# A four-layer graph network on one core: the scatter of sources by rank moves from the third node pass to the second, and one table is stored in rows of 2 KB

## Chip, cores and metric

The kernel runs on one core of one Trainium2 chip. The metric is the device time of one execution in microseconds; lower is better. Engines are called PE (matmul), DVE (vector), ACT (scalar), POOL (GpSimd) and SP (sync, which here only issues DMAs). A DMA is issued by an engine into a queue and carried out by 16 DMA engines that the queues share.

## The reference, cut to what matters

Four layers of layer norm, ReLU, a graph layer and a residual add, on 50,000 nodes of 256 features and 50,000 edges. The third layer is the one that the change is about:

```python
h = jnp.maximum(_layernorm(x, axis=-1), 0.0)          # before each of the four layers
x = x + _L1_gnn_ref(h, src, dst, edge_weight, w_nbr, w_own, bias)   # node pass 1
h = jnp.maximum(_layernorm(x, axis=-1), 0.0)
# _L2_gnn_ref(feature = h, ...):                                     # node pass 2
proj_s = feature @ W_s.T
proj_t = feature @ W_t.T
z = proj_s[src] + proj_t[dst]
e = (jnp.where(z >= 0, z, 0.2 * z) @ W_attn.T)[:, 0]
e_exp = jnp.exp(e - jax.ops.segment_max(e, src, num_segments=n)[src])
alpha = e_exp / jax.ops.segment_sum(e_exp, src, num_segments=n)[src]
agg = jax.ops.segment_sum(feature[src] * alpha[:, None], dst, num_segments=n)
x = x + agg @ W_fc.T + b_fc
```

The softmax of this layer runs over edges with one source, so the edges' source numbers are also needed in an order sorted by source. That order is a scatter: edge number e writes its source to row `pos[e]` of a table, `src_sorted`, where `pos` (the rank of the edge by source) has been known since the first layer.

## The kernel before

**Stages.** The program goes through its stages one after the other, with a barrier between them: a node pass of layer 0, the softmax and merge of layer 0, node pass 1, merge 1, node pass 2, `score_sources`, softmax and merge 2, node pass 3 and its merge. A node pass (`node_pass`, from L1736) works on 392 tiles of 128 nodes. Four tiles make a group, so there are 98 groups, and each buffer that a group uses exists four times (the "sides"): group H uses side H mod 4.

**What sets the order.** Each engine has its own instruction list, written by `pipeline` (L1015): a list of stages with lags. At step c an engine runs, in the order of the list, the stage with lag l for group c - l. Engines meet through counted semaphores only, and an engine that waits lets nothing behind it pass.

**Node pass 1.** Per group, SP loads `mixed` and `x` (512 KB each, L1808 and L1822) and stores two tables, `h1` and `own1`. ACT squares `mixed`. POOL takes the root of the sums (`root`, L2063, lag 0). DVE clamps it (L1877, lag 2), runs eight small steps on it (`ball`, L1887 to L1894), joins `xc` (L1952, both inputs in SBUF), takes statistics (L1939, L1973, L1976, lag 3); POOL makes `inv_std` of them (`deviation`, L2041, lag 3); DVE normalizes (L1997, lag 5). PE turns a tile with two transposes (L2106) and multiplies (L2128). DVE adds `own` (L1988).

**Node pass 2.** Per group, SP loads `x` (L1819) and stores four parts: `pair<-node_out` (half rows of the table `pair2`, 1 KB each at a pitch of 2 KB), `to_dst<-node_out` (rows of 1 KB), `own<-node_biased` (4 KB per partition) and `pair<-node_xn` (the other halves of the rows of `pair2`). DVE's `average` for group c begins with `xc` (L1908) and `biased` (L1909), and L1908 waits until all four stores of group c - 4, which had the same side, have landed. `normalize` (L1933) for group c stands in DVE's list behind `average` of group c + 1. PE turns the first tile of group c + 1 ahead of its products for the last tile of group c, so these last products wait for `normalize` of the next group. ACT copies the products into `out` (L2180), and SP stores a group when its last copy is made (L1843). POOL makes `inv_std` and then, in `keys`, copies four columns of `pos` and of the sources (L2049, L2050), waits for both copies, and issues four indirect DMAs (L2054), each of which writes 128 values of 4 bytes to `src_sorted`. The table `src_sorted` is first read after `score_sources`.

**After it.** `score_sources` gathers rows of `pair2` (2 KB) and `to_dst` (1 KB) by indirect DMAs that POOL issues (L2293, L2295) while DVE makes one-hot tiles (L2313, L2315).

## Time and profile before

| | us |
|---|---|
| median of three runs | 7792.8 (7792.51 to 7794.23) |
| the profiled execution | 7779.12 |
| its span | 7777.4 |
| node pass 1 in it | about 2150 to 3005 |
| node pass 2 in it | about 3618 to 4480 |
| PE busy / DVE / ACT / POOL | 5839.5 / 5209.4 / 3315.6 / 3876.2 |

A row of a list of groups gives line, engine, operation, output and inputs, the count, busy time, the mean of one in ns, and the idle time of the engine just before them with what ended it. A row of a timeline gives start, duration, engine, line and, in brackets, the idle time ahead of it and what ended that. "SPq" rows are DMA issues. A row of a DMA window gives packets, MB and the share of the time of the 16 DMA engines in that window.

### The profile page before, as it was taken

The page shows a single profiled execution, that of the slowest core. Times are in us where ns is not written, and L with a number is a line of the kernel's source. Part 1 is how long each engine was busy: PE and PEld are TensorE (multiplying, and loading weights), DVE is VectorE, ACT ScalarE, POOL GpSimd, SP SyncE. Part 2 cuts the span into 40 slices and gives each one's busy share as a digit, 9 for nine tenths or more (in the row PEclk, how much of TensorE's full clock was granted, in tenths as well). Part 3 has the DMA queues.
Part 4 walks back from the last instruction along what each step waited for, and adds up shares of the span by engine and source line. Part 5 has one row for each costly group of instructions (what it writes and reads, how often), then busy time and mean ns, then how long its engine had stood idle before and what let it go on. Part 6 is the DMA issues. An engine that isn't in the chain of part 4 may idle for free. (4 is left out here: it accounts for less than half of the span.)

```text
span 7777.4 us, 155361 instructions
## 1 busy us (share of the span) xinstructions
PE 5839.5 (75%) x23114; PEld 3656.9 (47%) x23115; DVE 5209.4 (67%) x18189; ACT 3315.6 (43%) x9563; POOL 3876.2 (50%) x4972
## 2 busy tenths in 40 slices
PE   4997999847779997677999967777686779400477
PEld 3774344336634443554444445555335668300365
DVE  5999777745579995455666656666784569533765
ACT  1993355205545552344444445454222557300155
POOL 1556777700022224766766677777460013577443
PEclk7999999979999998999999989999899999755799
DMA  2664333559867775787999866666208978422177
GB/s 59 211 211 129 101 104 103 170 164 337 307 213 247 249 248 196 248 309 259 308 305 306 290 196 205 204 204 202 63 7 280 339 252 228 130 54 55 50 234 249
DMA packets 970395, 1560.51 MB, mean 201 GB/s; under 512 B 125352, under 2 KB 736925, under 8 KB 970246
## 3 DMA queue, kind: packets, MB, share of 16 engines
q1 hardware_dynamic: 654502, 860.68, 33.7%
q10 hardware_dynamic: 188000, 410.91, 15.2%
q0 software_dynamic: 127744, 287.44, 13.5%
q14 instruction: 118, 0.97, 0.0%
q8 instruction: 31, 0.51, 0.0%
HBM read 861.17 MB, written 697.48 MB: 200 GB/s over the span
## 5 line engine op out<-in xcount | busy, mean ns | idle before, releaser
L2128 PE MATMUL node_p_out<-w,node_h_t 128*128 128x512 f32 (+2 forms) x6272 | 2176.8, 470 | 13.1 <-ACT node_h_t L2164 12.3
L1434 PE MATMUL merge_banks<-merge_rows,merge_mask 128*128 x6264 | 1537.5, 401 | 538.5 <-SPq L1365 139.8
L1434 PEld LDWEIGHTS merge_banks<-merge_rows,merge_mask 128*128 128x128 f32 x6264 | 1204.8, 198 | 871.2 <-issue 710.5
L1416 DVE TENSOR_SCALAR merge_mask<-ramp,dst_at,soft_at_step 128x128 f32<-128x128 f32 x2349 | 822.9, 353 | 778.0 <-PE merge_banks L1434 623.9
L2128 PEld LDWEIGHTS node_p_out<-w,node_h_t 128*128 128x128 f32 x6272 | 1013.9, 191 | 452.8 <-issue 396.9
L2041 POOL TENSOR_TENSOR node_inv_std<-node_var,node_minus_half 128x4 f32<-128x4 f32 x392 | 434.1, 1107 | 1428.9 <-DVE node_var L1926 857.4
L1498 ACT COPY merge_total<-merge_banks 128x512 f32<-128x512 f32 x784 | 458.1, 584 | 1097.0 <-PE merge_banks L1434 1014.4
L2106 PE MATMUL node_p_turn<-ident,node_xn 128*128 128x128 f32 x3136 | 620.6, 280 | 219.0 <-DVE node_xn L1933 116.4
L2106 PEld LDWEIGHTS node_p_turn<-ident,node_xn 128*128 128x128 f32 x3136 | 404.6, 141 | 768.2 <-issue 476.3
L2164 ACT ACTIVATE node_h_t<-node_p_turn 128x256 f32<-128x256 f32 x1568 | 601.3, 383 | 229.3 <-PE node_p_turn L2106 223.6
L1485 ACT COPY merge_banks<-merge_held 128x512 f32<-128x512 f32 x784 | 461.4, 589 | 228.2 <-PE merge_banks L1424 114.9
L2054 POOL DMA_INDIRECT src_sorted<-node_key,node_key_at x392 | 439.4, 1121 | 182.2 <-issue 95.5
L1580 POOL DMA_INDIRECT merge_rows<-h,merge_take_i x408 | 389.9, 956 | 147.8 <-issue 104.8
L2063 POOL TENSOR_TENSOR node_small<-node_small,node_half 128x4 f32<-128x4 f32 x98 | 105.2, 1074 | 712.1 <-ACT node_junk L2143 712.1
L2368 PE MATMUL score_p_h<-w,score_h_t 128*128 128x256 f32 x1568 | 453.0, 416 | 0.1
L2295 POOL DMA_INDIRECT score_b<-to_dst,score_take_b x392 | 375.4, 958 | 119.4 <-issue 119.4
L2293 POOL DMA_INDIRECT score_a<-pair,score_take_a x392 | 377.9, 964 | 104.9 <-issue 90.1
L2505 POOL DMA_INDIRECT score_a<-h,score_take_a x392 | 375.8, 959 | 106.3 <-issue 66.0
L1414 DVE TENSOR_SCALAR merge_mask<-ramp,dst_at 128x128 f32<-128x128 f32 x783 | 295.8, 401 | 180.9 <-PE merge_banks L1434 128.2
L2180 ACT COPY node_out<-node_p_out 128x512 f32<-128x512 f32 x392 | 229.4, 585 | 433.4 <-PE node_p_out L2128 430.2
L2689 PE MATMUL head_rows_p<-ident,head_rows_cols 128*128 128x128 f32 x16 | 3.6, 420 | 524.3 <-DVE head_rows_cols L2677 524.3
L1571 POOL TENSOR_TENSOR merge_rows<-soft_messages,soft_head_scores 128x256 f32 x408 | 236.8, 611 | 284.7 <-PE merge_banks L1434 195.6
(564 smaller groups left out, 11073.3 us busy)
## 6 DMA issues: line engine op xcount, KB each, us to landing
merge_held<-own ACTq DMA_DIRECT2D x196, 512.0 KB, 6.0
x<-merge_total ACTq DMA_DIRECT2D x196, 512.0 KB, 4.3
node_x<-x SPq DMA_DIRECT2D x196, 512.0 KB, 6.1
node_x<-in_x SPq DMA_DIRECT2D x194, 512.0 KB
merge_rows<-h_by_edge SPq DMA_DIRECT2D x408, 128.0 KB, 4.2
merge_rows<-by_edge SPq DMA_DIRECT2D x408, 128.0 KB, 3.7
h<-node_rows_h SPq DMA_DIRECT2D x98, 516.0 KB, 4.2
h_by_edge<-rank_src_of_src SPq DMA_DIRECT2D x49, 1024.0 KB, 4.6
```

Source lines behind the costliest of these rows:

```text
L1416: ins = nc.vector.tensor_scalar(mask[j][:], k.ramp[:, 0:P], columns(k.dst_at, s), columns(weight, s), ALU.is_equal, ALU.mult)
L1434: nc.tensor.matmul(banks[:, bass.ds(nc.s_assert_within(at[2 * j + 1], 0, (BANKS - 1) * 512, skip_runtime_bounds_check_because=small), D)], ...
L1485: nc.scalar.copy(two_banks(q, g), held[q.held][:, g:g + 2, :]).then_inc(seeded, 2)
L1498: nc.scalar.copy(total[q.total][:, g:g + 2, :], two_banks(q, g)).then_inc(kept, 2)
L1580: nc.gpsimd.indirect_dma_start(rows[:, (j + n) * D:(j + n + 1) * D], None, table, bass.IndirectOffsetOnAxis(take_i[:, j + n:j + n + 1], 0) ...
L2041: nc.gpsimd.tensor_tensor(inv_std[q.h][:], var[q.h][:], minus_half[:], ALU.pow).then_inc(std_made, 1)
L2054: nc.gpsimd.indirect_dma_start(k.src_sorted, bass.IndirectOffsetOnAxis(key_at[:, g:g + 1], 0), key[:, g:g + 1], None, bounds_check=k.NP - ...
L2106: ins = nc.tensor.transpose(p_turn[g % 2][:, c * P:(c + 1) * P], xn[q.h][:, g, c * P:(c + 1) * P], k.ident[:])
L2128: ins = nc.tensor.matmul(p_out[w][g % banks][:, 0:n], h_t[g][:, c * P:(c + 1) * P], matrix[:, c, :], start=c == 0, stop=c == 1)
L2164: nc.scalar.activation(h_t[g][:], p_turn[g % 2][:, 0:D], ACT.Relu).then_inc(rectified, 1)
L2293: nc.gpsimd.indirect_dma_start(a[m][:], None, table_src, bass.IndirectOffsetOnAxis(take_a[:, m:m + 1], 0)).then_inc(got[j // LAG], 16)
L2368: ins = nc.tensor.matmul(p_h[:, 0:D], h_t[j % RING][:, c * P:(c + 1) * P], k.w2[:, c, 2 * D:3 * D], start=c == 0, stop=c == 1)
```

## The change

POOL's stage `keys` moves from node pass 2 to node pass 1, behind `root` in the list. In node pass 2 the normalized tile is written into the output buffer, between the two products, so that `pair2` is stored by one DMA in whole rows of 2 KB. `out` becomes [P, G, 3, D]: source product, normalized tile, destination product. ACT's copy writes the first and third part, DVE's normalize the middle one. The stores become three: `pair`, `to_dst`, `own`. Which buffers are waited for is unchanged.

```diff
-    xn = both("xn", [P, G, D])
+    xn = both("xn", [P, G, D]) if layer != 2 else None
-    out = both("out", {..., 2: [P, 2, G, D], ...}[layer])
+    out = both("out", {..., 2: [P, G, 3, D], ...}[layer])
+    def normal(side, g):
+        return out[side][:, g, 1, :] if layer == 2 else xn[side][:, g, :]
...
-                    parts = [out[q.h][:, n] for n in range(2)] + [biased[q.h][:], xn[q.h][:]]
+                    parts = [out[q.h][:, :, 0:2, :].rearrange("p g n f -> p g (n f)"), out[q.h][:, :, 2, :], biased[q.h][:]]
...
-                    ins = nc.vector.tensor_scalar(xn[q.h][:, g, :], source[q.h][:, g, :], moments[q.h][:, g, 0:1],
+                    ins = nc.vector.tensor_scalar(normal(q.h, g), source[q.h][:, g, :], moments[q.h][:, g, 0:1],
...
-                1: [(join_lag, deviation), (0, root)],
-                2: [(0, deviation), (0, keys)],
+                1: [(join_lag, deviation), (0, root), (0, keys)],
...
-                        nc.scalar.copy(out[q.h][:, 0:2, g, :], p_out[0][g % banks][:].rearrange("p (n f) -> p n f", n=2)
+                        nc.scalar.copy(out[q.h][:, g, 0::2, :], p_out[0][g % banks][:].rearrange("p (n f) -> p n f", n=2)
...
-        node_pass(nc, k, 2, x2, tables=(pair2[:, 0:D], to_dst, own2, pair2[:, D:2 * D]))
+        node_pass(nc, k, 2, x2, tables=(pair2, to_dst, own2))
```

POOL at the end of node pass 1, before (`node_inv_std` is `deviation`, `node_small_4` is `root`):

```order
L2041 TENSOR_TENSOR node_inv_std<-node_var,node_minus_half 128x4
L2063 TENSOR_TENSOR node_small_4<-node_small_2,node_half 128x4
L2041 TENSOR_TENSOR node_inv_std<-node_var,node_minus_half 128x4
L2063 TENSOR_TENSOR node_small_4<-node_small_2,node_half 128x4
L2041 TENSOR_TENSOR node_inv_std<-node_var,node_minus_half 128x4 x3
```

Two short steps per group stand there. POOL at the same place, after (lines are five higher; `node_key_at` and `node_key` are the copies of `keys`):

```order
L2046 TENSOR_TENSOR node_inv_std<-node_var,node_minus_half 128x4
L2068 TENSOR_TENSOR node_small_4<-node_small_2,node_half 128x4
L2054 COPY node_key_at<-pos_i 128x4
L2055 COPY node_key<-fields 128x4
L2059 DMA src_sorted<-node_key,node_key_at 50176x1 x4
L2046 TENSOR_TENSOR node_inv_std<-node_var,node_minus_half 128x4
L2068 TENSOR_TENSOR node_small_4<-node_small_2,node_half 128x4
L2054 COPY node_key_at<-pos_i 128x4
L2055 COPY node_key<-fields 128x4
L2059 DMA src_sorted<-node_key,node_key_at 50176x1 x4
L2046 TENSOR_TENSOR node_inv_std<-node_var,node_minus_half 128x4 x3
```

Two copies and four indirect DMAs now stand between `root` of one group and the two short steps of the next.

SP in node pass 2, before (one load and the stores of one group, then the next load):

```order
L1819 DMA node_x<-x 128x1024
L1855 DMA pair<-node_out 128x4x256
L1855 DMA to_dst<-node_out 128x4x256
L1851 DMA own<-node_biased 128x1024
L1855 DMA pair<-node_xn 128x4x256
L1819 DMA node_x<-x 128x1024
```

SP at the same place, after:

```order
L1824 DMA node_x<-x 128x1024
L1860 DMA pair<-node_out 128x4x512
L1860 DMA to_dst<-node_out 128x4x256
L1856 DMA own<-node_biased 128x1024
L1824 DMA node_x<-x 128x1024
```

The second store of half rows is gone, and `own` is now the last store ahead of the next load.

## Rows read from the trace of the kernel before

**Rows 1.** Node pass 1, 2200 to 2900 us: groups of DVE and POOL.

```profile
L1952 DVE SCALAR_TENSOR_TENSOR node_xc<-node_mixed,node_small,node_x 128x256 f32<-128x256 f32 x330 | 157.6, 478 | 2.9
...
L1997 DVE TENSOR_SCALAR node_xn<-node_xc,node_moments,node_inv_std 128x256 f32<-128x256 f32 x330 | 132.5, 402 | 0.9
...
L2063 POOL TENSOR_TENSOR node_small<-node_small,node_half 128x4 f32<-128x4 f32 x83 | 89.5, 1078 | 149.3 <-ACT node_junk L2143 149.3
L2041 POOL TENSOR_TENSOR node_inv_std<-node_var,node_minus_half 128x4 f32<-128x4 f32 x83 | 83.7, 1008 | 381.3 <-DVE node_var L1976 381.3
```

**Rows 2.** Node pass 2, 3700 to 4400 us: groups of PE, POOL and DVE.

```profile
L2106 PE MATMUL node_p_turn<-ident,node_xn 128*128 128x128 f32 x654 | 127.4, 277 | 54.1 <-DVE node_xn L1933 54.1
...
L1908 DVE TENSOR_TENSOR node_xc<-node_x,own_bias 128x1024 f32<-128x1024 f32 x82 | 100.6, 1227 | 219.9 <-DMA pair<-node_xn 219.9
...
L2054 POOL DMA_INDIRECT src_sorted<-node_key,node_key_at x330 | 368.1, 1115 | 153.7 <-issue 80.6 <-POOL node_key L2050 73.1
L2041 POOL TENSOR_TENSOR node_inv_std<-node_var,node_minus_half 128x4 f32<-128x4 f32 x82 | 94.5, 1153 | 59.5 <-DVE node_var L1926 59.3
```

**Rows 3.** Timeline of node pass 2: one turn of the loop through the stores.

```profile
3804.98 0.37 SPq L1855 DMA_DIRECT2D pair<-node_out  x1
...
3813.07 1.22 DVE L1908 TENSOR_TENSOR node_xc<-node_x,own_bias 128x1024 f32<-128x1024 f32 x1 [3.84 <-DMA pair<-node_xn]
...
3817.92 1.38 DVE L1933 TENSOR_SCALAR node_xn<-node_xc,node_moments,node_inv_std 128x256 f32<-128x256 f32 x4 [0.44 <-issue]
3819.43 0.43 PE L2106 MATMUL node_p_turn<-ident,node_xn 128*128 128x128 f32 x2 [1.75 <-DVE node_xn L1933]
...
3821.68 0.58 ACT L2180 COPY node_out<-node_p_out 128x512 f32<-128x512 f32 x1 [1.31 <-PE node_p_out L2128]
3822.49 0.37 SPq L1855 DMA_DIRECT2D pair<-node_out  x1
...
3839.34 0.37 SPq L1855 DMA_DIRECT2D pair<-node_out  x1
```

**Rows 4.** DMA queue q1 in 3806.5 to 3808.5 us: stores of 1 KB rows.

```profile
q1 hardware_dynamic: 749, 0.75, 107.2%
```

**Rows 5.** The same in 3809 to 3810 us: the store of 4 KB rows.

```profile
q1 hardware_dynamic: 98, 0.39, 99.1%
```

**Rows 6.** The same in 4411.1 to 4412.1 us: `pair<-node_xn`, a load behind it.

```profile
q1 hardware_dynamic: 192, 0.20, 95.0%
```

**Rows 7.** The same in 4434.6 to 4435.6 us: `pair<-node_xn`, no load behind it.

```profile
q1 hardware_dynamic: 330, 0.33, 101.4%
```

**Rows 8.** POOL's queue q0 in node pass 2, 3700 to 4400 us.

```profile
q0 software_dynamic: 10560, 0.19, 1.1%
```

**Rows 9.** Timeline of POOL in node pass 2: one group's `deviation` and `keys`.

```profile
3825.31 1.06 POOL L2041 TENSOR_TENSOR node_inv_std<-node_var,node_minus_half 128x4 f32<-128x4 f32 x1 [0.16 <-DVE node_var L1926]
3826.33 0.18 POOL L2049 COPY node_key_at<-pos_i 128x4 int32 x1
...
3831.43 1.08 POOL L2054 DMA_INDIRECT src_sorted<-node_key,node_key_at  x1 [0.30 <-issue]
```

**Rows 10.** `score_sources`: L2313 over the run (min/median/max), then groups, 4500 to 5300 us.

```profile
L2313 DVE TENSOR_SCALAR score_at_low<-ramp,score_low x392: 275/278/524, 4499.4 to 5507.3; 128x128 f32<-128x128 f32 x196
...
L2313 DVE TENSOR_SCALAR score_at_low<-ramp,score_low 128x128 f32<-128x128 f32 x308 | 94.3, 306 | 0.3 <-issue 0.2
...
L2293 POOL DMA_INDIRECT score_a<-pair,score_take_a x311 | 299.8, 964 | 83.0 <-issue 71.0 <-POOL score_take_b L2271 11.1 <-PE score_p_turn L2359 0.9
```

**Rows 11.** Timeline at the start of node pass 1.

```profile
2158.23 1.04 POOL L2063 TENSOR_TENSOR node_small<-node_small,node_half 128x4 f32<-128x4 f32 x1 [538.11 <-ACT node_junk L2143]
...
2171.26 1.01 POOL L2063 TENSOR_TENSOR node_small<-node_small,node_half 128x4 f32<-128x4 f32 x1
...
2175.53 0.16 DVE L1877 TENSOR_SCALAR node_small<-node_small 128x4 f32<-128x4 f32 x1
...
2209.49 0.17 DVE L1877 TENSOR_SCALAR node_small<-node_small 128x4 f32<-128x4 f32 x1
```

More of the change, by code:

```diff
@@ L1767, in node_pass @@
         xc, biased = both("xc", [P, G, D]), both("biased", [P, G, D])
+    if layer == 1:
         key_at, key = ph.sb("key_at", [P, S * G], I32), ph.sb("key", [P, S * G])
         keyed, key_put = ph.sem("keyed"), ph.sem_per_slot("key_put", S)
-    if layer == 1:
         own = both("own", [P, G, D])
-    xn = both("xn", [P, G, D])
+    xn = both("xn", [P, G, D]) if layer != 2 else None
     stats, moments = both("stats", [P, G, 6]), both("moments", [P, G, 2])
@@ L1776, in node_pass @@
     h_t = [ph.sb(f"h_t{n}", [P, D]) for n in range(G)]
-    out = both("out", {0: [P, 1, G, D + 3], 1: [P, 1, G, D], 2: [P, 2, G, D], 3: [P, 1, G, P + 8]}[layer])
+    out = both("out", {0: [P, 1, G, D + 3], 1: [P, 1, G, D], 2: [P, G, 3, D], 3: [P, 1, G, P + 8]}[layer])
     junk = [ph.sb(f"junk{n}", [P, D]) for n in range(2)]
+    def normal(side, g):
+        return out[side][:, g, 1, :] if layer == 2 else xn[side][:, g, :]
     p_turn = [ph.ps(f"p_turn{n}", [P, 512]) for n in range(2)]
@@ L1996, in normalize_tile @@
                         dve.wait_ge(turned, G * q.last)
-                ins = nc.vector.tensor_scalar(xn[q.h][:, g, :], source[q.h][:, g, :], moments[q.h][:, g, 0:1],
+                ins = nc.vector.tensor_scalar(normal(q.h, g), source[q.h][:, g, :], moments[q.h][:, g, 0:1],
                                               inv_std[q.h][:, g:g + 1], ALU.subtract, ALU.mult)
@@ L2086, in _ @@
                 0: [(0, deviation), (after_lag, size)],
-                1: [(join_lag, deviation), (0, root)],
-                2: [(0, deviation), (0, keys)],
+                1: [(join_lag, deviation), (0, root), (0, keys)],
             }.get(layer, [(0, deviation)]))
-            if layer == 2:
+            if layer == 1:
                 for h in range(S):
@@ L2105, in turn @@
                 for c in range(2):
-                    ins = nc.tensor.transpose(p_turn[g % 2][:, c * P:(c + 1) * P], xn[q.h][:, g, c * P:(c + 1) * P],
+                    ins = nc.tensor.transpose(p_turn[g % 2][:, c * P:(c + 1) * P], normal(q.h, g)[:, c * P:(c + 1) * P],
                                               k.ident[:])
```

## The prediction

> **What bounds the kernel now.** The change touches two stages and nothing else, so I read these two, first by their groups, then by timelines.
>
> In node pass 1 the reader should look at the idle column of DVE: its heavy instructions wait for nobody, 2.9 and 0.9 us in 700 us [rows 1]. DVE is the bound there. 83 groups pass in these 700 us, so a group takes 8.43 us. POOL has two short steps per group of 1.08 and 1.01 us and waits the rest of the time [rows 1].
>
> In node pass 2, 82 groups pass in 700 us, 8.54 us each. PE waits 54.1 us for the normalized tile, DVE waits 219.9 us for the last store, and POOL waits 59.5 us and is thus nearly full [rows 2]. The timeline shows the loop behind PE's wait: stores are issued at 3804.98, the last lands when L1908 starts at 3813.07, normalize runs from 3817.92, PE's transpose comes at 3819.43, the last copy starts at 3821.68 and the next-but-one group is stored at 3822.49; the turn after that ends at 3839.34 [rows 3]. Two turns cover four groups in 34.36 us, 8.59 us a group, which is the pace of the stage. About 8 us of each turn are the landing of the stores. The groups between follow PE, so the loop spans two groups, and **a microsecond off the landing is half a microsecond per group**. The most to be had is PE's wait: 54.1 / 82 = 0.66 us a group, 65 us over 98 groups.
>
> **Node pass 2: stores.** What is the landing made of? Rows of 1 KB pass at 16 x 2.0 us x 1.072 / 749 = 45.8 ns a packet [rows 4], those of 4 KB at 16 x 1.0 x 0.991 / 98 = 161.8 ns [rows 5]. That is 38.7 ns per KB and 7.1 ns for the packet itself. Joining 512 pairs of 1 KB into 2 KB saves 512 x 7.1 / 16 = 0.23 us per group. The bytes are the same. The SP issue that goes is worth nothing: the DMA engines are busy behind it.
>
> **Node pass 2: scatter.** Its packets take 1.1% of 700 us of the DMA engines [rows 8], 0.09 us per group. POOL's time in this stage is worth nothing more, since what POOL makes (`inv_std`) is used a step later. Together the landing shortens by 0.32 us, a group by 0.16 us, the stage by 98 x 0.16 = **15.7 us**.
>
> What isn't known is the last store of a burst. With a load of `x` queued behind, `pair<-node_xn` passes at 16 x 0.95 / 192 = 79 ns a packet [rows 6]; without one, at 16 x 1.014 / 330 = 49 ns [rows 7]. So 30 ns a packet are lost to the load that is queued behind, on 192 packets at least (0.36 us) and on all 512 at most (0.96 us). After the change `own` with its 4 KB rows stands in that place. If it loses as much per byte, nothing changes; if it loses nothing, another 0.18 to 0.48 us a group go, 18 to 47 us; if the load reaches further ahead into larger packets and costs twice as much, 18 us come back and the gain is gone. I take the same loss per byte, since it is the one that a row shows.
>
> The normalized tile and the product are written with the same counts of elements to a buffer of another shape, ACT's copy in two pieces as before; I price this at nothing. The copy's 0.58 us [rows 3] lie beside PE's tile time, and a tenth more would stay there.
>
> **Node pass 1: POOL's time.** The four DMAs and two copies take from 3826.33 to 3832.51, 6.18 us, in one instance [rows 9]. On average POOL needed 8.54 - 59.5 / 82 = 7.81 us in pass 2 for `deviation` and `keys`. With `root` that is 7.81 + 1.08 = **8.89 us** in pass 1, more than DVE's 8.43. But the indirect DMAs of pass 2 are stretched: 1115 ns against 964 in `score_sources` [rows 2, 10]. Without the stretch, 8.89 - 4 x 0.151 = **8.29 us**. The stretch comes beside DVE's long adds with two inputs in SBUF, 1227 ns each [rows 2]. Pass 1 has such instructions too, the joins, 157.6 us against 2 x 100.6 in as many microseconds [rows 1, 2]. In that proportion the stretch would be 0.47 us and POOL at 8.76; if waits also shrink with the length (478 against 1227 ns), 0.18 and 8.47. So POOL comes out at 8.5 to 8.8, just about the pace of DVE, having had 6 us to spare.
>
> **Node pass 1: DVE beside the scatter.** In `score_sources` a scalar instruction of DVE takes 278 ns in the median, 306 in the mean and 524 at most, beside 622 indirect DMAs in 800 us [rows 10]. 28 ns on average, then, and up to 246. Pass 1 gets 392 in some 843 us, 0.6 of that density: 17 ns. DVE has nine scalar instructions per group (four of L1997, five on small tiles), so 0.15 us a group are added on the engine that is the bound, 8.58 us. Ends: 0, if none falls in the window, and 4 x 0.246 = 0.98 us if each indirect DMA catches one.
>
> DVE at 8.58 and POOL at 8.5 to 8.8 in one chain: I take 8.65 us a group, 0.22 more, 98 x 0.22 = **21.6 us**. Behind POOL's scatter stands `deviation`, which normalize needs only two steps later, and `root` of the next group, which L1877 needs two steps later. In the middle of the stage both have time.
>
> At its start they have not. The first four roots came at 2158.23 to 2171.26 and DVE's clamp of the fourth at 2175.53 [rows 11]. Three times 1.04 + 6.18 us, then `deviation` and `root`, puts the fourth root's end at 2181.9: 6.4 us late. Four groups later, at 8.3 us each, the clamp would be at 2215.1 against 2209.49 [rows 11]. So **6 us** are lost at the start, once.
>
> DMA time is no cost in pass 1: 0.09 us a group on engines that DVE doesn't wait for [rows 1].
>
> **Sum.** 6 + 21.6 - 15.7 = +11.9 us. The profiled execution would go from 7779.1 to 7791.0 us. It lies 13.7 us under the median of 7792.8, which the prediction is made against, so **7804.7 us**.
>
> **The rivals.**
>
> (a) *Faster: the last store is free again.* `own` in 4 KB packets isn't held up by the load behind it. For: nothing held up the same store in the middle of the burst [rows 5]. Against: in the middle no load stood behind it. The stage gains 15.7 + 18 to 47 us, pass 1 costs about 15: near -32 us, 7761.
>
> (b) *Slower: POOL takes over as the bound of pass 1.* The scatter's stretch stays as in pass 2, POOL needs 8.89 us and DVE waits for `root` in every group. For: the joins are spread over the whole group. Against: they are short. Cost 98 x 0.46 + 6 = 51 us, less 15.7: 7828. It decides from 8.58 us on, where DVE alone would stand. DVE caught by every indirect DMA (0.98 us a group) would give 7792.8 + 96 + 6 - 15.7 = 7879 as the far end.
>
> (c) *No change.* The loop keeps its length, for the load reaches further ahead, and POOL stays hidden in pass 1: +6 + 15 - 0, or with less lock +6: 7799 to 7814.
>
> (d) *A full lock.* A scalar instruction of DVE that starts during an indirect DMA waits until its end. At 392 x 0.964 us in 843 us, 45% of them would wait 0.48 us on average, 0.22 us on nine instructions, 1.9 us a group, +190 us: 7983. The mean of 306 ns against 278 speaks against it, as by this rule it would be some 600 [rows 10]. The Trainium skill, SBUF — State Buffer, "Who interferes with whom", says that VectorE in a 2-port mode and GpSimd lock each other out of a shared port pair for the whole instruction; by it the change would be this slow, and the trace shows only a short part of it.
>
> **How the numbers follow.** The forecast's own range is about 0 to +25 us. Chances: forecast 0.50 (0.32 of it within 0.2%, 0.18 above), (a) 0.20, (b) 0.20, (c) 0.07, (d) 0.03. 0.2%, or 15.6 us, is about what a measurement of this kernel can tell from no change. Faster 0.20; within 0.2% 0.32 + 0.07 = 0.39; slower 0.18 + 0.20 + 0.03 = 0.41. For 8 in 10 the range leaves out the lower half of (a), the far end of (b) and (d): 7765 to 7845.
>
> **What would show it.** In pass 1: the pace of a group (8.65 forecast; 8.43 if all is hidden; 8.9 for (b)), idle time of DVE's L1877 in front of it "<- POOL" (none in the loop by the forecast, 0.3 us a group for (b)), the mean of the nine scalar instructions (17 ns more), the first transpose of PE some 6 us later. In pass 2: L1908 starts 7.6 to 7.7 us after the first store's issue instead of 8.0; the pace is near 8.4; packets of 2 KB near 84 ns; the last microsecond of `own` shows whether the load behind it slows it. The prediction is wrong if the loop in pass 2 isn't what sets its pace, or if DVE in pass 1 has slack that no idle time shows.

## The result

The changed kernel takes **7815.1 us** in the median (7806.3 to 7824.2), the kernel before, run beside it, 7792.4 (7780.7 to 7805.1). The ratio is 1.0031, 95% interval 1.0022 to 1.0040: slower by 0.3%, 22.7 us. The forecast was 7805 with a range of 7765 to 7845.

By stages, in the two profiled executions (span 7777.4 before, 7818.5 after; they lie 41.1 us apart, since the one before was 13.3 us under its median and the other 5.1 over):

| stage | before, us | after, us | difference | forecast |
|---|---|---|---|---|
| node pass 1 | 863.4 | 883.4 | +19.9 | +27.6 |
| node pass 2 | 866.2 | 866.8 | +0.6 | -15.7 |
| `score_sources` | 1029.1 | 1035.5 | +6.4 | 0 |
| merge of layer 2 | 519.9 | 526.5 | +6.6 | 0 |

The last two rows are not the change's: their code is the same, and in the profiles of the twelve runs below they lie between -2 and +3 us (`score_sources`) and between -6 and +4 us (that merge), whatever part of the change is in. What is left is a loss in node pass 1, as forecast but smaller, and a gain in node pass 2 that didn't come. The loss is clear of the spread: in the profiles below node pass 1 takes 879.5 to 883.4 us with the whole scatter in it, and 859.7 to 864.0 with none or half of it.

**Node pass 1.** Groups of DVE and POOL in the changed kernel, 2200 to 2900 us. They answer to [rows 1]; lines are five higher.

```profile
L1957 DVE SCALAR_TENSOR_TENSOR node_xc<-node_mixed,node_small,node_x 128x256 f32<-128x256 f32 x326 | 155.9, 478 | 2.9
...
L2002 DVE TENSOR_SCALAR node_xn<-node_xc,node_moments,node_inv_std 128x256 f32<-128x256 f32 x325 | 132.8, 409 | 0.8
...
L1894 DVE TENSOR_SCALAR node_small<-node_small 128x4 f32<-128x4 f32 x82 | 17.6, 214 | 2.8
L1882 DVE TENSOR_SCALAR node_small<-node_small 128x4 f32<-128x4 f32 x81 | 16.5, 203 | 16.0 <-issue 13.4
L1895 DVE TENSOR_SCALAR node_small<-node_small 128x4 f32<-128x4 f32 x82 | 15.8, 192 | 0.0
L1897 DVE TENSOR_SCALAR node_small<-node_small 128x4 f32<-128x4 f32 x82 | 15.5, 189 | 2.8
...
L2059 POOL DMA_INDIRECT src_sorted<-node_key,node_key_at x328 | 335.9, 1024 | 151.1 <-issue 75.5 <-POOL node_key L2055 71.6 <-DVE node_var L1981 3.7
L2046 POOL TENSOR_TENSOR node_inv_std<-node_var,node_minus_half 128x4 f32<-128x4 f32 x82 | 87.9, 1072 | 1.1
L2068 POOL TENSOR_TENSOR node_small<-node_small,node_half 128x4 f32<-128x4 f32 x82 | 87.6, 1068 | 10.1 <-ACT node_junk L2147 9.6
```

The counterparts of L1897, L1894 and L1895 before, in the same stretch:

```profile
L1892 DVE TENSOR_SCALAR node_small<-node_small 128x4 f32<-128x4 f32 x83 | 14.1, 170 | 2.9
...
L1889 DVE TENSOR_SCALAR node_small<-node_small 128x4 f32<-128x4 f32 x83 | 14.1, 170 | 2.9
...
L1890 DVE TENSOR_SCALAR node_small<-node_small 128x4 f32<-128x4 f32 x83 | 13.5, 162 | 0.0
```

POOL has lost its idle time: the 149.3 and 381.3 us ahead of `root` and `deviation` [rows 1] are 10.1 and 1.1. DVE still never waits for POOL. But some of its small steps take longer in the mean: the clamp (L1882) and L1894 203 and 214 ns where they took 170, L1895 192 where it took 162, L1897 189 where it took 170.

The first and last start of the clamp (98 groups), after and before, tell the pace:

```profile
L1882 DVE TENSOR_SCALAR node_small<-node_small x98: 170/170/432, 2166.7 to 2999.1; 128x4 f32<-128x4 f32 x98
```

```profile
L1877 DVE TENSOR_SCALAR node_small<-node_small x98: 161/170/177, 2159.3 to 2972.0; 128x4 f32<-128x4 f32 x98
```

832.4 us against 812.7, 19.7 more: all of the stage's loss lies between these starts. The median is still 170 ns, but the longest is 432.

The timeline shows when a step is held. Two indirect DMAs of the changed kernel with a clamp beside them:

```profile
2275.41 0.97 POOL L2059 DMA_INDIRECT src_sorted<-node_key,node_key_at  x1 [0.30 <-issue]
2276.01 0.36 DVE L1882 TENSOR_SCALAR node_small<-node_small 128x4 f32<-128x4 f32 x1 [0.40 <-issue]
...
2293.32 0.97 POOL L2059 DMA_INDIRECT src_sorted<-node_key,node_key_at  x1 [0.30 <-issue]
...
2293.58 0.17 DVE L1882 TENSOR_SCALAR node_small<-node_small 128x4 f32<-128x4 f32 x1
```

The first clamp starts 0.60 us into the DMA and ends with it, at 2276.37; the second starts 0.26 us into it and isn't held. Counted over 2200 to 2900 us for L1882 and L1894: of 48 that start in the first 0.5 us of an indirect DMA none is held, of 46 that start 0.5 to 0.8 us into one 39 are, and each of these ends with the DMA (within 0.04 us).

**Node pass 2.** Groups of the changed kernel, 3740 to 4440 us, then a turn of its loop, then three windows of queue q1: 3851.0 to 3852.5 us (rows of 2 KB), 3855.4 to 3856.4 (`own`, a load behind it), 4490.4 to 4490.9 (`own`, none behind it).

```profile
L2110 PE MATMUL node_p_turn<-ident,node_out 128*128 128x128 f32 x652 | 127.1, 277 | 57.5 <-DVE node_out L1938 57.5
L1913 DVE TENSOR_TENSOR node_xc<-node_x,own_bias 128x1024 f32<-128x1024 f32 x81 | 99.3, 1226 | 219.2 <-DMA own<-node_biased 219.2
L2046 POOL TENSOR_TENSOR node_inv_std<-node_var,node_minus_half 128x4 f32<-128x4 f32 x82 | 98.9, 1206 | 605.4 <-DVE node_var L1931 605.4
```

```profile
3832.11 0.38 SPq L1860 DMA_DIRECT2D pair<-node_out  x1
...
3840.16 1.23 DVE L1913 TENSOR_TENSOR node_xc<-node_x,own_bias 128x1024 f32<-128x1024 f32 x1 [3.46 <-DMA own<-node_biased]
...
3849.60 0.38 SPq L1860 DMA_DIRECT2D pair<-node_out  x1
```

```profile
q1 hardware_dynamic: 272, 0.56, 102.8%
...
q1 hardware_dynamic: 54, 0.22, 100.1%
...
q1 hardware_dynamic: 48, 0.20, 98.7%
```

The waits of PE and DVE are those of [rows 2] (POOL, without the scatter, waits 605.4 us for DVE's variance where it waited 59.3), and the landing is 3840.16 - 3832.11 = 8.05 us, as in [rows 3]. A packet of 2 KB takes 16 x 1.5 x 1.028 / 272 = 90.7 ns here where some 84 were forecast. `own` as the last store passes at 16 x 1.0 x 1.001 / 54 = 297 ns a packet with a load behind it and at 16 x 0.5 x 0.987 / 48 = 165 without.

### The profile page after: what moved, and what is told of

Its sections match the earlier page's. It is cut to its first block and busy times, and to the rows that moved or that the text cites. A ratio compares the mean times of both kernels' runs of the same rounds, so it can differ in the third digit from the quotient of the medians.

```text
span 7818.5 us, 155082 instructions
## 1 busy us (share of the span) xinstructions
PE 5844.5 (75%) x23114; PEld 3655.7 (47%) x23115; DVE 5220.9 (67%) x18189; ACT 3317.0 (42%) x9563; POOL 3861.7 (49%) x4972
## 5 line engine op out<-in xcount | busy, mean ns | idle before, releaser
L2110 PE MATMUL node_p_turn<-ident,node_xn 128*128 128x128 f32 x2352 | 466.9, 280 | 148.2 <-DVE node_xn L2002 111.0
L2110 PEld LDWEIGHTS node_p_turn<-ident,node_xn 128*128 128x128 f32 x2352 | 297.9, 141 | 475.2 <-issue 202.0
L2059 POOL DMA_INDIRECT src_sorted<-node_key,node_key_at x392 | 402.0, 1025 | 179.8 <-issue 89.5
L2343 DVE TENSOR_TENSOR score_z<-score_p_a,score_b 128x256 f32<-128x256 f32 x392 | 165.2, 422 | 321.6 <-ACT score_p_a L2433 304.4
```

The lines of the kernel that those rows point to most:

```text
L2059: nc.gpsimd.indirect_dma_start(k.src_sorted, bass.IndirectOffsetOnAxis(key_at[:, g:g + 1], 0), key[:, g:g + 1], None, bounds_check=k.NP - ...
L2110: ins = nc.tensor.transpose(p_turn[g % 2][:, c * P:(c + 1) * P], normal(q.h, g)[:, c * P:(c + 1) * P], k.ident[:])
```

## Experiments

In the tables, the landing is the median time from the issue of the first store to DVE's first add in node pass 2 over some 70 bursts. Where that add no longer waits for the stores there is none. Before it is 7.92 us, after 8.03. (The expectations count it from a slightly earlier edge of the issue, 0.15 us longer.)

### First four: the parts, and the last store

**e1_scatter_only.** In the kernel before (the scatter's two tiles move with it):

```diff
+    if layer == 1:
         key_at, key = ph.sb("key_at", [P, S * G], I32), ph.sb("key", [P, S * G])
...
-                1: [(join_lag, deviation), (0, root)],
-                2: [(0, deviation), (0, keys)],
+                1: [(join_lag, deviation), (0, root), (0, keys)],
```

> The kernel before with the scatter alone moved to node pass 1; the stores of node pass 2 stay four, with 1 KB rows. Theory: node pass 1 bears the whole loss of the change, +20 us (10 at its start, 0.12 us a group in its middle), and node pass 2 gets little back from it, at most 0.09 us of DMA time on a landing, so 0 to -5 us. Total 15 to 20 us over the kernel before. Rival: the scatter's packets are what held node pass 2 up, and it gets 10 us or more shorter; then the 2 KB rows cost something. Total +10 or less.

**e2_rows_only.** In the changed kernel (the two tiles move back as well):

```diff
-    if layer == 1:
         key_at, key = ph.sb("key_at", [P, S * G], I32), ph.sb("key", [P, S * G])
...
-                1: [(join_lag, deviation), (0, root), (0, keys)],
+                1: [(join_lag, deviation), (0, root)],
+                2: [(0, deviation), (0, keys)],
```

> The changed kernel with the scatter back in node pass 2; only the 2 KB rows are left of the change. Theory: joining the rows saves 0.59 us of the stores, but own as the last store loses more to the load behind it (0.79 us a burst rather than 0.52), so the landing stays at 8.0 us and the kernel within 5 us of the one before. Node pass 1 as before, 863 us. Rival: the joined rows are a gain by themselves and the scatter's move ate it: 10 to 16 us faster than before.

**e3_own_not_last.** In the changed kernel:

```diff
-                    parts = [out[q.h][:, :, 0:2, :]..., out[q.h][:, :, 2, :], biased[q.h][:]]
+                    parts = [out[q.h][:, :, 0:2, :]..., biased[q.h][:], out[q.h][:, :, 2, :]]
...
-        node_pass(nc, k, 2, x2, tables=(pair2, to_dst, own2))
+        node_pass(nc, k, 2, x2, tables=(pair2, own2, to_dst))
```

> The changed kernel with the order of the three stores of node pass 2 as pair, own, to_dst: the last one ahead of the next load has rows of 1 KB again, not of 4 KB. Theory: the load slows a 1 KB store by about 0.5 us (as pair<-node_xn before) and own in the middle passes at 160 ns a packet; the landing shortens from 8.0 to 7.7 us, node pass 2 by 10 to 15 us, total about 7803 where the changed kernel has 7815. Rival: it is not the last store's size; the landing stays at 8.0 us and the time at 7815.

**e4_load_late.** In the changed kernel SP no longer loads `x` in node pass 2; POOL does, ahead of `deviation`, which gets a lag of 3:

```diff
+            def load_late(q):
+                if not q.new:
+                    pool.wait_ge(bias_in, q.last)
+                if not (isinstance(q.H, int) and q.H <= store_lag):
+                    ahead = (q.h + 1) % S
+                    pool.wait_ge(t_put[ahead], 16 * n_put * (q.i if ahead == 0 else q.i - 1))
...
+                nc.gpsimd.dma_start(x[q.h][:]..., turned_group(x_in, q.H)).then_inc(x_got[q.h], 16)
...
+                2: [(0, load_late), (3, deviation)],
```

> The changed kernel with the load of x in node pass 2 taken off SP's queue: POOL issues it once the stores that it stood behind have landed. Theory: own then passes at 160 ns a packet throughout, the landing is 7.2 us instead of 8.0, a group of node pass 2 takes 0.4 us less, 39 us in all: 7776. Rival: something else sets the pace (PE, the bytes), or the load slows the next burst by as much as it slowed this one: within 10 us of 7815.

The kernel before took 7781.1 us beside these.

| kernel | us | ratio (95%) | node pass 1 | node pass 2 | landing |
|---|---|---|---|---|---|
| e1_scatter_only | 7805.1 | 1.0029 (1.0019 to 1.0040) | 879.5 | 868.2 | 8.03 |
| e2_rows_only | 7766.1 | 0.9977 (0.9967 to 0.9988) | 860.1 | 855.7 | 7.71 |
| e3_own_not_last | 7795.5 | 1.0020 (1.0010 to 1.0029) | 880.6 | 862.0 | 7.92 |
| e4_load_late | 7857.6 | 1.0096 (1.0079 to 1.0112) | 881.5 | 920.3 | 9.14 |

e1 loses 24 us where 15 to 20 were expected, and the theories of e2 and e4 fell. The joined rows by themselves **are** a gain, 15 us by the medians, 10.5 of them in node pass 2 of the profile, and the rival of e2 holds. The landing there is 0.2 us shorter, though `own` is the last store there too. So the last store by itself is not what ate the gain; putting another last (e3) brings 0.1 us on the landing and 5 us on the stage, half of the least expected. And the load can't be had for nothing elsewhere: issued by POOL after the landing (e4) it goes out at about the time of the next burst, in the median 0.6 us behind the issue of that burst's first store, and runs beside it.

DMA issues (count, KB each, median us to landing) of the changed kernel and of e4, and DVE's group of e4, all from 3740 to 4440 us:

```profile
to_dst<-node_out SPq DMA_DIRECT2D x81, 512.0 KB, 5.4
own<-node_biased SPq DMA_DIRECT2D x81, 512.0 KB, 6.8
```

```profile
own<-node_biased SPq DMA_DIRECT2D x77, 512.0 KB, 7.9
...
to_dst<-node_out SPq DMA_DIRECT2D x76, 512.0 KB, 6.0
```

```profile
L1913 DVE TENSOR_TENSOR node_xc<-node_x,own_bias 128x1024 f32<-128x1024 f32 x76 | 93.1, 1225 | 248.5 <-DMA own<-node_biased 248.5
```

`own` lands 7.9 us after its issue instead of 6.8, and DVE waits 248.5 / 76 = 3.3 us a group for it instead of 219.2 / 81 = 2.7. `to_dst` lands 6.0 us after its issue instead of 5.4, and `pair` after 4.3 in both. So behind the stores the load slows the tail of one store; beside the next burst it delays the last two. (e4 moves the load to a later time and to another queue at once; which of the two counts isn't shown.)

What was left to explain: with the scatter gone from node pass 2, both kinds of stores got slower, 1 KB (e1: landing +0.1 where a little less was expected) and 2 KB (8.03 against 7.71 in e2). Counted over the middle of the stage, packets of 2 KB take 88.8 ns in the changed kernel and 85.3 in e2, those of 1 KB 49.1 and 46.2. In the merge ahead of it (4 KB: 187.8 to 189.3 ns) the packets of all these runs take the same time, so it belongs to this stage.

### Next four: why packets get longer, and what node pass 1 pays for

Without the scatter two things are different for the stores: POOL is idle, and the scatter's two tiles (64 bytes of a partition each) are gone, so everything allocated behind them moves by 128 bytes. `node_out` begins at byte 126,592 of a partition in the changed kernel, 128 past a multiple of 256. In e2 it begins at 126,720, a multiple of 256, as at 143,104 before.

**e5_spare_tiles.** In the changed kernel, node pass 2:

```diff
         xc, biased = both("xc", [P, G, D]), both("biased", [P, G, D])
+        spare = [ph.sb(f"spare{n}", [P, S * G]) for n in range(2)]
```

> The changed kernel with two unused tiles of 64 bytes a partition in node pass 2, where the scatter's tiles stood: node_out and all that is allocated behind it lie at the addresses of e2_rows_only again. It asks why every packet of the stores takes some 4% longer without the scatter in that stage (2 KB: 88.8 ns against 85.3, 1 KB: 49.1 against 46.2), so that the landing is 8.17 us instead of 7.87. Theory A, addresses: the packets take 85 and 46 ns again, node pass 2 is 856 us long and the time near 7804 where the changed kernel has 7815. Theory B, POOL at work in the stage is what makes the difference: nothing changes, 867 us.

**e6_pool_busy.** In the changed kernel, node pass 2:

```diff
+            def busy(q):
+                if not (isinstance(q.H, int) and q.H == 0):
+                    pool.wait_ge(idled, 5 * q.H)
...
+                for n in range(5):
+                    nc.gpsimd.tensor_tensor(junk[0][:, n * G:n * G + G], k.ident[:, 0:G], k.ident[:, 0:G], ALU.pow
+                                            ).then_inc(idled, 1)
...
+                2: [(0, deviation), (0, busy)],
```

> The changed kernel with POOL kept busy in node pass 2: five powers on a spare tile per group (some 5.4 us), no DMA, no address moved. Theory B, an idle POOL lengthens the packets: 85 and 46 ns, node pass 2 near 856 us. Theory A (addresses) or C (the scatter's own DMAs): packets of 88 and 49 ns as in the changed kernel, node pass 2 867 us, the time within 5 us of it.

**e7_pass1_powers.** In e2_rows_only, `busy` with `half` as its operand and a tile of its own:

```diff
-                1: [(join_lag, deviation), (0, root)],
+                1: [(join_lag, deviation), (0, root), (0, busy)],
```

> e2_rows_only (scatter in node pass 2) with POOL kept busy in node pass 1 instead: five powers on a spare tile per group where the changed kernel has its four indirect DMAs, so POOL is nearly as full but issues no DMA. Theory, DVE's scalar instructions held by the DMAs: a group of node pass 1 takes 8.48 us as before, DVE's scalar instructions keep 170 ns, and only the start is late, 8 to 10 us; total 7775. Rival, POOL full is the cause: 8.58 to 8.62 us a group, node pass 1 near 880 us, total 7785.

**e8_late_wait.** In e2_rows_only:

```diff
                     if not q.new:
                         dve.wait_ge(normed, q.last)
-                        dve.wait_ge(t_put[q.h], 16 * n_put * q.i)
                     nc.vector.tensor_tensor(xc[q.h][:], x[q.h][:], across(k.own_bias), ALU.add).then_inc(joined, 1)
-                    nc.vector.tensor_tensor(biased[q.h][:], x[q.h][:], across(k.both_bias), ALU.add).then_inc(bias_in, 1)
...
                 nc.vector.tensor_scalar(var[q.h][:], ...).then_inc(var_made, 1)
+                if layer == 2:
+                    if not q.new:
+                        dve.wait_ge(t_put[q.h], 16 * n_put * q.i)
+                    nc.vector.tensor_tensor(biased[q.h][:], x[q.h][:], across(k.both_bias), ALU.add).then_inc(bias_in, 1)
```

> e2_rows_only with DVE's wait for the landed stores in node pass 2 moved behind the first add, the statistics and the variance of the group; only biased, which the store reads, waits for it. Theory, the loop through the landing sets the pace of the stage: 3.5 us less in a loop of two groups, so PE's wait of 0.57 us a group goes nearly whole and the stage is 45 to 56 us shorter: 7710 to 7720. Rival: POOL (7.8 us a group with the scatter) or the DMA queue (7.5 us a group) is next at 8.2 or more, and 15 to 25 us come: 7741 to 7751.

The kernel before took 7782.2 us beside these.

| kernel | us | ratio (95%) | node pass 1 | node pass 2 | landing |
|---|---|---|---|---|---|
| e5_spare_tiles | 7778.3 | 0.9999 (0.9989 to 1.0009) | 881.2 | 846.0 | 7.54 |
| e6_pool_busy | 7800.7 | 1.0027 (1.0017 to 1.0037) | 881.8 | 866.3 | 8.04 |
| e7_pass1_powers | 7766.5 | 0.9982 (0.9972 to 0.9991) | 863.9 | 856.0 | 7.71 |
| e8_late_wait | 7756.4 | 0.9966 (0.9952 to 0.9980) | 859.7 | 845.0 | - |

**It is the address.** Two tiles that nothing uses take 20.8 us off node pass 2, nearly twice what theory A gave, and half a microsecond off the landing; a busy POOL takes nothing off. Queue q1 over 700 us of the stage (3740 to 4440), packets, MB and share: the changed kernel, then e6, then e5.

```profile
q1 hardware_dynamic: 109651, 213.46, 91.4%
```

```profile
q1 hardware_dynamic: 109314, 213.39, 91.3%
```

```profile
q1 hardware_dynamic: 112457, 218.86, 88.0%
```

A packet of the mean mix takes 16 x 700 x 0.914 / 109651 = 93.4 ns, 93.5 with POOL busy, and 87.6 with the spare tiles. By size: 2 KB 88.8 against 84.6, 1 KB 49.1 against 46.1. The same 1 KB rows in one window each, 3853.8 to 3854.8 us of the changed kernel and 3850.4 to 3851.2 of e5:

```profile
q1 hardware_dynamic: 348, 0.37, 109.9%
```

```profile
q1 hardware_dynamic: 303, 0.31, 109.1%
```

16 x 1.0 x 1.099 / 348 = 50.5 ns, and 16 x 0.8 x 1.091 / 303 = 46.1.

The Trainium skill, DMA: Bandwidth & Descriptors, "How a descriptor splits into AXI transactions", says that a descriptor which doesn't start at a multiple of 256 bytes begins its first transaction at the boundary below, and that the bytes ahead of its start still cost beats of 32 bytes. By that rule, an estimate, 128 bytes are four more beats for every packet read from `node_out`, whatever its size. The trace agrees in part: 3.0 ns more for 1 KB, 4.2 for 2 KB.

These packets are not all of it. 512 x (3.0 + 4.2) / 16 = 0.23 us a burst, half of the 0.49 us that the landing loses. The other half is at the tail. Counted over the same 700 us, in the changed kernel 98 packets of 4 KB a group take over 190 ns, 296 in the mean, in e5 only 70, 297 in the mean, where the rest take 159 to 162; that is 0.84 against 0.61 us a burst. And `own` gets slower without a load behind it too, 165 ns in the changed kernel. In e5, 4477.2 to 4478.0 us:

```profile
q1 hardware_dynamic: 82, 0.34, 101.9%
```

16 x 0.8 x 1.019 / 82 = 159 ns, though its tile `node_biased` begins 96 bytes past a multiple of 256 in both. So the address of `node_out` is shown to be the cause; that the beats are the whole way by which it costs is not.

**Node pass 1.** With five powers per group in the place of the DMAs the stage is as long as before. e7, 2200 to 2900 us, and the clamp over the stage:

```profile
L2056 POOL TENSOR_TENSOR node_powed<-node_half 128x4 f32<-128x4 f32 x415 | 420.4, 1036 | 0.0
L2078 POOL TENSOR_TENSOR node_small<-node_small,node_half 128x4 f32<-128x4 f32 x83 | 89.7, 1081 | 112.3 <-ACT node_junk L2158 112.3
L1896 DVE TENSOR_SCALAR node_small<-node_small 128x4 f32<-128x4 f32 x83 | 14.1, 170 | 2.9
```

```profile
L1884 DVE TENSOR_SCALAR node_small<-node_small x98: 169/170/204, 2156.9 to 2970.1; 128x4 f32<-128x4 f32 x98
```

2970.1 - 2156.9 = 813.2 us, as before, and L1896, the counterpart of L1894, has 170 ns again. Of DVE's 913 steps on tiles of 128x4 here 453 overlap a step of POOL, and the longest of these takes 207 ns. So work on POOL as such costs DVE nothing. The tiles that follow have the same addresses in this run as in the changed kernel (`powed` is as large as the scatter's two), so addresses are not what node pass 1 pays for either. The limit of this run is that POOL still waits 112.3 us in 700, where the changed kernel leaves it 11.

**e8.** The wait for landed stores is gone from the head of the group, but only 11 us of 45 came. Groups of e8, 3700 to 4400 us:

```profile
L2113 PE MATMUL node_p_turn<-ident,node_out 128*128 128x128 f32 x680 | 134.0, 279 | 27.8 <-DVE node_out L1940 27.8
...
L1940 DVE TENSOR_SCALAR node_out<-node_xc,node_moments,node_inv_std 128x256 f32<-128x256 f32 x338 | 116.8, 408 | 206.1 <-PE node_p_turn L2113 122.9 <-POOL node_inv_std L2048 83.1
```

That is less than even its rival's 15 to 25. DVE now waits for POOL's `inv_std`, which stands behind the four indirect DMAs of the group ahead: POOL, nearly full before [rows 2], is the next bound by this, as the rival said, and e12 tries it.

### Last four: which tile, how much of the load, half a scatter

**e9_out_aligned.** e5 with the two spare tiles behind `h_t` instead:

```diff
     h_t = [ph.sb(f"h_t{n}", [P, D]) for n in range(G)]
+    if layer == 2:
+        spare = [ph.sb(f"spare{n}", [P, S * G]) for n in range(2)]
     out = both("out", {0: ...
```

> e5_spare_tiles with the two unused tiles placed behind node_h_t instead of ahead of node_stats: node_h_t keeps the changed kernel's address (128 bytes past a multiple of 256), node_out starts at a multiple of 256 as in e5_spare_tiles. It asks which of the two tiles' addresses lengthens the packets. Theory A1, node_out, which the stores read: packets of 85 and 46 ns, landing 7.7 us, node pass 2 846 us as in e5_spare_tiles. Theory A2, node_h_t, which ACT writes and PE reads: packets of 89 and 49 ns, 867 us as in the changed kernel.

**e10_all_aligned.** The changed kernel with two unused tiles of 160 and 224 bytes:

```diff
+    if layer == 2:
+        before_x = ph.sb("before_x", [P, 40])
     x = both("x", [P, G, D])
...
+    if layer == 2:
+        before_h = ph.sb("before_h", [P, 56])
     h_t = [ph.sb(f"h_t{n}", [P, D]) for n in range(G)]
```

> The changed kernel with unused tiles that put node_x, node_xc, node_biased, node_h_t and node_out of node pass 2 all at multiples of 256 bytes (in e5_spare_tiles node_x, node_xc and node_biased start 96 bytes past one). Theory: the load behind the last store is slow because of what stands in own and x, so with these aligned too own's last packets of 4 KB fall from 305 ns towards 159 and the landing from 7.7 to about 7.0 us; node pass 2 near 815 us. Rival: the 305 ns are a store and a load at once, whatever their address: 846 us as in e5_spare_tiles.

**e11_half_half.** In the changed kernel, with the tiles of `keys` in both stages and its waits halved:

```diff
-                for g in range(q.h * G, q.h * G + G):
+                first = q.h * G + (0 if layer == 1 else 2)
+                for g in range(first, first + 2):
...
+                2: [(0, deviation), (0, keys)],
```

> The changed kernel with the scatter split: POOL makes two of a group's four indirect DMAs in node pass 1 and the other two in node pass 2 (the tiles of the scatter exist in both, so node pass 2 has the addresses of e5_spare_tiles). POOL has some 2.6 us a group to spare in node pass 1. Theory, DVE's scalar instructions held by the DMAs: half of the 0.13 us a group stays, 8.52 to 8.54 us. Rival, POOL's fullness: it goes whole, 8.45 to 8.48 us a group. Either way the start is 4 to 5 us late instead of 10. Node pass 2 about 850 us. Total 7768 to 7775.

**e12_half_late.** e11 with the diff of e8.

> e11_half_half with the late wait of e8_late_wait: node_out at a multiple of 256 bytes, rows of 2 KB, half of the scatter in either stage, and DVE's wait for the landed stores behind the statistics. Theory: in e8_late_wait POOL's four indirect DMAs held inv_std back (83 us of DVE's wait in 700 us), and with two the stage goes to PE's own pace, 7.9 to 8.1 us a group in the place of 8.25, node pass 2 815 to 830 us, node pass 1 864 as in e11_half_half; total 7730 to 7750, the fastest of all. Rival: the stage has another bound at 8.25 (the DMA queue, 7.5 us a group of which PE's pace leaves no more free); then 845 us and 7760.

The kernel before took 7778.3 us beside the first three and 7780.4 beside the last.

| kernel | us | ratio (95%) | node pass 1 | node pass 2 | landing |
|---|---|---|---|---|---|
| e9_out_aligned | 7777.4 | 0.9997 (0.9987 to 1.0007) | 880.0 | 846.6 | 7.54 |
| e10_all_aligned | 7778.6 | 0.9999 (0.9989 to 1.0008) | 880.7 | 844.2 | 7.53 |
| e11_half_half | 7767.8 | 0.9986 (0.9976 to 0.9996) | 864.0 | 851.0 | 7.56 |
| e12_half_late | **7707.7** | **0.9903** (0.9887 to 0.9920) | 860.8 | 788.2 | - |

e9 settles the tile: `node_out`, which `pair` and `to_dst` are read from; `node_h_t`, 128 bytes past a multiple of 256 there, costs nothing. e10 shows that the load behind `own` is another matter: with `node_biased` and `node_x` at multiples of 256 too, the slow packets of 4 KB go from 305 ns to 295 only, the others stay at 159, and 2 us come at most.

In e11 half of the DMAs cost node pass 1 nothing, not half. Its rows, 2200 to 2900 us, and the clamp:

```profile
L2061 POOL DMA_INDIRECT src_sorted<-node_key,node_key_at x165 | 179.8, 1090 | 100.3 <-POOL node_key L2056 72.3 <-issue 25.9 <-DVE node_var L1982 1.9
...
L2070 POOL TENSOR_TENSOR node_small<-node_small,node_half 128x4 f32<-128x4 f32 x82 | 87.4, 1066 | 148.0 <-ACT node_junk L2150 148.0
L2047 POOL TENSOR_TENSOR node_inv_std<-node_var,node_minus_half 128x4 f32<-128x4 f32 x83 | 86.7, 1044 | 73.2 <-DVE node_var L1982 73.2
...
L1895 DVE TENSOR_SCALAR node_small<-node_small 128x4 f32<-128x4 f32 x83 | 14.1, 170 | 2.9
```

```profile
L1883 DVE TENSOR_SCALAR node_small<-node_small x98: 164/170/180, 2160.0 to 2973.3; 128x4 f32<-128x4 f32 x98
```

813.3 us again, and no clamp over 180 ns. My theory was half wrong: DVE's steps aren't held in proportion to the DMAs. They are held where the later part of a DMA falls beside them, and with (148.0 + 73.2) / 83 = 2.7 us of slack POOL's DMAs lie elsewhere in the group: 2 of 908 steps of DVE on tiles of 128x4 overlap an indirect DMA here, 542 of 897 in the changed kernel. In node pass 2 the other half does cost, 5 us (851.0 against 846.0 in e5; the whole costs 10, 855.7 in e2). What stays open is whether a POOL as full as 8.5 us a group, without a DMA, would cost something as well; that wasn't tried.

e12 puts the pieces together. Its node pass 2, 3700 to 4400 us, groups and queue q1:

```profile
L2115 PE MATMUL node_p_turn<-ident,node_out 128*128 128x128 f32 x714 | 136.3, 273 | 0.0
...
L1934 DVE TENSOR_TENSOR node_biased<-node_x,both_bias 128x1024 f32<-128x1024 f32 x87 | 106.6, 1225 | 162.4 <-DMA own<-node_biased 162.4
```

```profile
q1 hardware_dynamic: 120907, 233.97, 96.2%
```

PE no longer waits at all, and DVE's wait for the landing (162.4 us) hides beside it. In node pass 2 it differs from e8 in half of the indirect DMAs alone, so POOL was e8's bound: 845.0 us against 788.2. The stage goes at PE's pace of 7.75 us a group, 78 us shorter than before, and beats the expectation of 815 to 830 us by 27. This kernel is 1.0% faster than the one before and, by the two ratios, 1.3% faster than the changed one.

## Why the prediction was right in its sum and wrong in a term

**The range and the sign.** 7815 lies in the range, and slower by more than 0.2% had the largest chance (0.41). But the sum was off by 10 us through two errors that partly cancel: +27.6 - 15.7 was forecast, +19.9 + 0.6 came. That it still came out slower and in the range is in part luck: the larger error, 16 us, is of the size of the whole term for node pass 2.

**Start of node pass 1: right.** Forecast 6 us, since the fourth root would come late. The first eight clamps of the changed kernel:

```profile
L1882 DVE TENSOR_SCALAR node_small<-node_small x8: 170/170/171, 2166.7 to 2223.3; 128x4 f32<-128x4 f32 x8
```

They span 56.6 us; before it was 2209.49 - 2159.3 = 50.2 [rows 11]. 6.4 us.

**Pace of node pass 1: DVE's part right, the rest too much.** Of the 19.7 us, 13.3 are left for the 90 groups behind, 0.148 us a group. The term of DVE's held steps was 0.15; the rows show it in other portions: 33 and 44 ns on L1882 and L1894, 30 and 19 on L1895 and L1897, 7 on each of the four normalizations [rows 1], 0.154 us in all, and none on the medians. The further 0.07 for "DVE at 8.58 and POOL at 8.5 to 8.8 in one chain" didn't come, 6.9 us of the 21.6: POOL, full but for 11 us in 700, kept DVE waiting nowhere. That is the mis-sized term. Rival (b), POOL as the bound at 8.89, fell with it: its DMAs took 1024 ns, between the two rows that I had for them [rows 2, 10]. Rival (d), the full lock, fell at its price of 190 us, but half of it is there: a held clamp does wait until the DMA's end, but none that starts in the DMA's first 0.5 us is held, and the reciprocals (L1884, L1896) never are, 180 ns at most. The Trainium skill, SBUF — State Buffer, "Who interferes with whom", says that VectorE in a 2-port mode and GpSimd block each other for the whole instruction. The trace agrees on its end and not on its start: the longest L1882 here is 432 ns, 262 more than its median, a quarter of a DMA.

**Node pass 2, the stores: the step was right, and something beside it took it away.** With `node_out` at a multiple of 256 bytes, as before the change, the step can be seen alone: the landing goes from 7.92 to 7.54 us in e5, 0.38 where 0.32 was forecast, and the stage from 866.2 to 846.0, 20 us where 15.7 were forecast. e2 parts it: 10.5 us from the joined rows (forecast 11.3), 10 from the scatter's leaving (forecast 4.4; why it is twice as much stays open). The step that failed is the sentence "The normalized tile and the product are written with the same counts of elements to a buffer of another shape ...; I price this at nothing." I looked at shapes and counts, not at where the buffer begins. Moving two tiles of 64 bytes to another stage, lines that the diff ahead of the prediction leaves out, put `node_out` 128 bytes past a multiple of 256, and that costs 21 us, the whole gain and some more; no term of the sum stood for an address.

A sign that packets of one size differ stood in my own rows. `pair<-node_xn` without a load behind it took 49 ns a packet [rows 7], the 1 KB rows of `node_out` 45.8 [rows 4]. I put the difference down to nothing; `node_xn` begins at byte 121,824, 224 past a multiple of 256. That the 3 ns come from there isn't shown, and the stage's last burst speaks against the address alone. The same store there, 4477.6 to 4478.4 us before:

```profile
q1 hardware_dynamic: 299, 0.30, 106.0%
```

16 x 0.8 x 1.06 / 299 = 45 ns, from the same tile.

**The last store: near the case I took.** With a load behind it `own` loses 297 - 165 = 132 ns per 4 KB, 33 ns per KB; 30 were seen on `pair<-node_xn` [rows 6, 7]. Counted over a burst (packets of 4 KB over 190 ns; before, of 1 KB over 60) it is 0.84 us against 0.55, so the load reaches further ahead in larger packets, but not twice as far; in e5 it is 0.61, about the case I took. By e3 the choice of the last store is worth 5 us. Rival (a) fell.

**Rival (c)** gave the right time for node pass 2, and half of its reason: the loop kept its length, and of the 0.49 us that the address costs, 0.23 lie in more slow packets of `own` ahead of the load, and 0.23 in longer packets of the other two stores.

**The loop itself: right, and worth more than I gave it.** "The most to be had is PE's wait, 65 us": e12 took 78 by leaving PE no wait at all. The other 13 are PE's busy time, which fell from 645.85 / 82 = 7.88 us a group (3700 to 4400 us before) to 650.0 / 84 = 7.74 (3700 to 4350 in e12); I had taken it as fixed.

## What to carry to other kernels

When a change adds or drops a tile, however small, look at where the tiles behind it begin: stores read from a buffer 128 bytes past a multiple of 256 took 5 to 7% longer here, on a stage whose loop runs through their landing (4 KB stores from a tile 96 bytes past one lost nothing, so try it and don't assume it). Where an engine waits for landed stores, ask which of its instructions writes what the store reads, and put the wait ahead of that one only. An engine with work moved onto it costs little while it has slack to place it: half of the scatter cost nothing in node pass 1 and 5 us in node pass 2, where the whole cost 20 in the one and 10 in the other.

## What the runs showed of the hardware that I had not expected

- A store from an SBUF buffer that begins 128 bytes past a multiple of 256 takes 49.1 ns per 1 KB packet instead of 46.1, and 88.8 per 2 KB instead of 84.6. With it go 0.5 us of the landing and 21 us of the stage (e5, e9), half of that through the stores' own packets and half through more slow packets of the store behind them. 96 bytes past such a multiple cost a store of 4 KB packets nothing, 159 ns in e5 and e10.
- A load queued behind a store slows the store's last packets, 297 against 165 ns for 4 KB, and alignment changes that little (305 to 295 in e10). A load issued from POOL's queue when the store has landed costs the next burst more, 9.14 us of landing against 8.03 (e4).
- A scalar step of DVE on a small tile that starts 0.5 to 0.8 us into an indirect DMA of POOL (some 0.98 us long) is held to its end, 39 of 46 starts of L1882 and L1894, up to 432 and 456 ns for 170; of 48 that start earlier in it none is (changed kernel). With two DMAs a group hardly a step falls beside one, and the clamp takes 180 ns at most (e11).
